# A fused audio tower (blur, attention, mixture of experts): blur moved to matrix products, attention in float32 on pairs of batches, pipeline reordered and unrolled

**Profile.** One profiled execution on the slowest core, in us unless ns is written; L12 is line 12 of the kernel. 1 busy time (PEld: TensorE's weight loads), 2 busy tenths in 40 slices (PEclk: granted clock), 3 DMA queues, 4 the chain that ended last, 5 costly groups with the idle time before them and its releaser, 6 DMA issues.

```text
span 195.3 us, 2813 instructions
## 1 busy us (share of the span) xinstructions
PE 151.7 (78%) x674; PEld 85.0 (44%) x674; DVE 146.3 (75%) x522; ACT 101.2 (52%) x177; POOL 83.2 (43%) x85
## 2 busy tenths in 40 slices
PE   0095907992779988967999899989999749959942
PEld 0033504951554636443745465464464436422401
DVE  6694889799999999799655967977886584372531
ACT  0201903514493687566538876876885854441420
POOL 8354492079914725563520460253253244005270
PEclk9999995768585999999759999999999985975995
DMA  4995690330004500660271048019009205605401
GB/s 124 180 228 90 177 237 14 109 107 0 0 2 103 115 2 8 128 114 0 71 152 27 0 90 155 0 42 202 0 3 196 49 3 126 119 3 146 86 10 27
DMA packets 16629, 15.86 MB, mean 81 GB/s; under 512 B 6946, under 2 KB 11552, under 8 KB 16618
## 3 DMA queue, kind: packets, MB, share of 16 engines
q1 hardware_dynamic: 15626, 14.81, 33.6%
q0 software_dynamic: 368, 0.82, 2.8%
q10 hardware_dynamic: 624, 0.10, 0.4%
HBM read 12.73 MB, written 1.18 MB: 71 GB/s over the span
## 4 chain that ended last, share of the span: by engine, by line
DVE 22%; PE 22%; DMA 13%; issue 9%; SPq 1%; POOLq 1%; POOL 1%; DVEq 0%
DMA w_bc<-w_dram 11%; PE expert L894 6%; PE hidden L882 5%; DVE yw L632 4%; PE hidden L883 3%; DVE which L740 2%; DMA w_dram<-w_t 2%; PE values L1027 2%; PE small L987 2%; DVE w_sb L765 2%; DVE split L676 2%; PE mixed L1006 2%; DVE gap L738 1%; DVE best L733 1%; DVE xh L843 1%
## 5 line engine op out<-in xcount | busy, mean ns | idle before, releaser
L498 ACT ACTIVATE g_sb<-hidden,b_f 128x512 f32<-128x512 f32 x64 | 41.4, 684 | 34.6 <-PE hidden L883 34.4
L894 PE MATMUL expert<-g_sb,w_sb 128*64 128x512 f32 x128 | 38.2, 678 | 1.7 <-DVE yw L632 1.6
L882 PE MATMUL hidden<-x2t,w_hi 128*128 128x512 f32 x64 | 32.2, 503 | 0.1
L632 DVE SCALAR_TENSOR_TENSOR yw<-expert,b_sb,w_bc 128x512 f32<-128x512 f32 x32 | 23.7, 746 | 10.3 <-PE expert L894 5.3
L450 POOL TENSOR_TENSOR y<-yw 128x512 f32<-128x512 f32 x8 | 10.2, 1273 | 48.1 <-DVE yw L632 48.1
L883 PE MATMUL hidden<-x2t,w_lo 128*128 128x512 f32 x64 | 27.6, 431 | 0.0
L901 PE MATMUL expert<-mask,ident 128*128 128x512 bf16 x48 | 15.2, 473 | 9.7 <-DVE y_all L860 9.7
L882 PEld LDWEIGHTS hidden<-x2t,w_hi 128*128 128x128 f32 x64 | 13.3, 209 | 20.0 <-issue 15.8
L905 PE MATMUL turned<-ident,split 128*128 128x128 f32 x64 | 11.4, 305 | 13.6 <-DVE split L680 13.6
L453 POOL TENSOR_TENSOR y<-y,yw 128x512 f32<-128x512 f32 x8 | 10.3, 1291 | 14.8 <-DVE yw L632 14.8
L905 PEld LDWEIGHTS turned<-ident,split 128*128 128x128 f32 x64 | 7.3, 150 | 21.1 <-DVE split L680 16.3
(11 more groups left out here) (111 smaller groups left out, 308.1 us busy)
## 6 DMA issues: line engine op xcount, KB each, us to landing
w_bc<-w_dram SPq DMA_DIRECT2D x16, 512.0 KB, 6.0
x_sb<-in_x SPq DMA_DIRECT2D x3, 672.0 KB, 6.8
y_all<-y_all SPq DMA_DIRECT2D x6, 224.0 KB, 2.7
out<-h_all SPq DMA_DIRECT2D x8, 128.0 KB, 3.0
w_sb<-in_L_ffn_W POOLq DMA_DIRECT2D x3, 256.0 KB, 5.2
x_sb<-in_x SPq DMA_DIRECT2D x1, 560.0 KB
x_sb<-in_x SPq DMA_DIRECT2D x1, 336.0 KB, 5.5
x_sb<-in_x SPq DMA_DIRECT2D x3, 90.0 KB, 7.7
```

Source lines behind the costliest of these rows:

```text
L498: nc.scalar.activation(g_sb[e][:], hidden[e % 2][:], ACT.Gelu, bias=b1_f[:, e:e + 1]).then_inc(g_ready, 1)
L632: V.scalar_tensor_tensor(out=yw[p][:], in0=expert[p % 2][:], scalar=b2_sb[:, p:p + 1], in1=w_bc[c.parity][:, p], op0=ALU.add, op1=ALU.mult ...
L882: MM(hidden[e % 2][:], w1_hi[:, e], x2, start=True, stop=False)
L894: last = MM(expert[p % 2][half * C:(half + 1) * C], w2_sb[:, e], g_sb[e][:], start=True, stop=True)
```

**Starting point.**

| what | before |
|---|---|
| time, median of 3 runs | 196.96 us (194.42 to 197.12) |
| span of the profiled execution | 195.3 us |
| TensorE busy | 151.7 us, 78% |
| VectorE busy | 146.3 us, 75% |
| ScalarE busy | 101.2 us, 52% |
| GpSimd busy | 83.2 us, 43% |
| data moved | 15.86 MB, mean 81 GB/s |
| chain that ended last: w_bc read back from memory | 11% of the span |

**Task.**

```python
def tok(x, taps):
    x = max_pool_same(x, 2, 1)            # neighbours in time
    x = conv1d(x, taps, 'SAME')           # three taps, each channel alone
    return max_pool_same(x, 2, 2)         # 256 -> 128 time steps

def attn(x):                              # per batch, 128 x 64
    Q, K, V = x @ Wq + bq, x @ Wk + bk, x @ Wv + bv
    return softmax(causal(Q @ K.T / 8)) @ V

def ffn(x):
    xn = layernorm(x) * gamma + beta
    top_vals, top_idx = top_k(xn @ Wr + br, 2)
    w = softmax(top_vals)                 # scattered to eight columns, w_full
    return sum(w_full[e] * (gelu(xn @ W1[e] + b1[e]) @ W2[e] + b2[e]) for e in range(8))

h = tok(x, taps)
h = h + attn(layernorm(h))
h = h + ffn(layernorm(h))
```

**Change tried.**

- The blur is three banded 128x128 float32 matrices made from the taps; four products for each group of batches give the even and odd outputs. The transfers that shift rows, the 4-term arithmetic on GpSimd and VectorE, and the five-row load of the first group are gone.
- The first normalisation stays float32 (no split into two terms). Two batches share the 128 partitions (64 channels each), and the weights of Q, K and V are block diagonal, so a tile is two transposes, two 256-column products and two 128-column ones. The scores of two batches use the two halves of the partitions.
- The first layer norm's moments of a tile are taken in the step ahead of its projection, no longer by groups in the first steps. Subtract and multiply are one VectorE instruction for each batch.
- All eight first products of the experts (`up`) and their activations run in the step of "route", on two sets of `g_sb`; the second products (`down`) run in the next step.
- All steps are written out (12 of them, no loop). VectorE's order within a step is another, as is TensorE's.
- The expert weights' second term, folded with gamma, is made on VectorE; the weights' loads are issued later from GpSimd's queue.

```diff
+            def blur_group(g):
+                lo, hi = GROUPS[g]
+                width = (hi - lo) * C
+                even, odd = (hidden, expert, hidden, expert, expert)[g]
+                y_even = y_all[:, 0, lo:hi].rearrange("p b c -> p (b c)")
+                y_odd = y_all[:, 1, lo:hi].rearrange("p b c -> p (b c)")
+                pe.wait_ge(y_ready, g + 1)
...
+                MM(even[:, 0:width], blur[:, 0], y_odd, start=True, stop=False)
+                MM(even[:, 0:width], blur[:, 1], y_even, start=False, stop=True).then_inc(z_done, 1)
+                MM(odd[:, 0:width], blur[:, 2], y_even, start=True, stop=False)
+                MM(odd[:, 0:width], blur[:, 1], y_odd, start=False, stop=True).then_inc(z_done, 1)
```

VectorE's step after the change, in its order:

```diff
+            def step(k):
+                p, t, r, d, o = k, k - 1, k - 2, k - 3, k - 4
...
+                if live(o):
+                    dve.wait_ge(closed, o + 1)
+                    V.tensor_tensor(o_part[:], pair_halves[:, :, 0], batches(h2_all, o), ALU.add).then_inc(o_step, 1)
+                    dve.wait_ge(o_step, o + 1)
+                    V.tensor_tensor(batches(h2_all, o), pair_halves[:, :, 1], o_part[:], ALU.add).then_inc(o_ready, 1)
+                if live(p + 1) and k >= 1:
+                    moments_1(p + 1)
+                    normalise_1(p + 1)
+                if live(r):
+                    dve.wait_ge(lg_done, r + 1)
...
+                if live(d):
+                    combine(d, 0)
+                if live(r):
...
+                        last = V.max(best[:, j], lg[:, j])
...
+                    V.tensor_tensor(gap[:, :, 0], best[:, :, 0], best[:, :, 1], ALU.subtract)
+                    V.tensor_tensor(gap[:, :, 1], best[:, :, 1], best[:, :, 0], ALU.subtract).then_inc(gap_ready, 1)
+                if live(p):
+                    dve.wait_ge(v_done, p + 1)
...
+                if live(r):
...
+                        last = V.max_index(which[:, j], best[:, j], lg[:, j])
...
+                if live(d):
+                    combine(d, 1)
...
+                if live(t):
+                    dve.wait_ge(attn_done, t + 1)
+                    V.reciprocal(rsum[:], mixed[:].rearrange("p (j c) -> p j c", j=J)[:, :, C]).then_inc(rsum_ready, 1)
+                    dve.wait_ge(rsum_ready, t + 1)
+                    for j in range(J):
+                        last = V.scalar_tensor_tensor(out=h2_all[:, J * t + j], in0=mixed[:, j * T:j * T + C],
+                                                      scalar=rsum[:, j:j + 1], in1=h_all[:, J * t + j],
+                                                      op0=ALU.mult, op1=ALU.add)
+                    last.then_inc(h2_ready, 1)
...
+                        last = V.bn_stats(stats2[:, j], h2_all[:, J * t + j])
...
+                        last = V.bn_aggr(mom2[:, j], stats2[:, j])
...
+                    V.tensor_scalar(ve2[:], mom2[:, :, 1], 1.0 + EPS, EPS * EPS, ALU.mult, ALU.add).then_inc(ve2_ready, 1)
+                if live(r):
+                    dve.wait_ge(tanh_ready, r + 1)
...
+                    V.tensor_tensor(w_sb[:].rearrange("p e j -> p j e"), hot_w[:, :, 0], hot_w[:, :, 1],
+                                    ALU.add).then_inc(w_sb_ready, 1)
+                if live(d):
+                    combine(d, 2)
+                if live(t):
+                    dve.wait_ge(rstd2_ready, t + 1)
+                    for j in range(J):
+                        last = V.tensor_scalar(xh2[:, j], h2_all[:, J * t + j], mom2[:, j, 0:1], rstd2[:, j:j + 1],
+                                               ALU.subtract, ALU.mult)
+                    last.then_inc(xh2_ready, 1)
...
+                    V.tensor_copy(split2[:, :, 0].bitcast(F32R), xh2[:]).then_inc(hi2_ready, 1)
...
+                    V.tensor_tensor(split2[:, :, 1], xh2[:], split2[:, :, 0], ALU.subtract).then_inc(split2_ready, 1)
+                if live(r):
+                    dve.wait_ge(w_turned, r + 1)
...
+                    V.tensor_scalar(w_t[:], turned[0:E * J, 0:T], 0.5, None, ALU.mult).then_inc(w_t_ready, 1)
+                if live(p):
+                    dve.wait_ge(scores_done, p + 1)
+                    V.tensor_reduce(top[p % 2][:].rearrange("p (s i) -> p s i", s=2),
...
+                if live(d):
+                    combine(d, 3)
...
+                if k < 3:
+                    pool_z(k + 2)
```

More of the change, by code:

```diff
@@ L319, in _ @@
[L319 to L325, removed]
@@ L346, in step @@
[L346 to L353, removed]
+            load_group(0)
+            sp.dma_start(x_sb[T - 1:T, :, 0:2], rows[T - 1:T]).then_inc(x_ends, 16)
@@ new lines, in _ @@
+            sp.dma_start(x_sb[T - 1:T, :, 2], rows[T - 1:T, :, 1]).then_inc(x_ends, 16)
+            for g in range(1, len(GROUPS)):
+                load_group(g)
+            def step(k):
+                r, o = k - 2, k - 4
+                if live(o):
+                    sp.wait_ge(o_ready, o + 1)
+                    sp.dma_start(out[J * o:J * (o + 1)].rearrange("j t c -> t j c"),
+                                 batches(h2_all, o)).then_inc(stored, 16)
+                if live(r):
+                    i, turns = r % 2, r // 2 + 1
+                    sp.wait_ge(w_t_ready, r + 1)
+                    sp.dma_start(w_dram[i].rearrange("(a t) -> a t", t=T), w_t[:]).then_inc(w_spilled[i], 16)
+                    sp.wait_ge(w_spilled[i], 16 * turns)
@@ L484, in _ @@
+            for k in range(STEPS):
+                step(k)
         @block.scalar
@@ new lines, in step @@
+                if live(r):
+                    gelu(r, 0)
+                    gelu(r, 1)
+                    act.wait_ge(gap_ready, r + 1)
+                    nc.scalar.activation(tanh_gap[:], gap[:], ACT.Tanh, scale=0.5).then_inc(tanh_ready, 1)
+                    for e in range(2, E):
+                        gelu(r, e)
+                        if k == 2 and e == 3:
+                            copy_even(4)
+            copy_even(0)
+            for k in range(STEPS):
+                step(k)
@@ new lines, in moments_1, with normalise_1 @@
+                dve.wait_ge(mom1_ready, n + 1)
+                V.tensor_scalar(ve1[:], mom1[:, :, 1], EPS, None, ALU.add).then_inc(ve1_ready, 1)
+            def normalise_1(n):
+                dve.wait_ge(rstd1_ready, n + 1)
+                if n >= 1:
+                    dve.wait_ge(x1_turned, n)
+                for j in range(J):
+                    last = V.tensor_scalar(xh1[:, j % 2, j // 2], h_all[:, J * n + j], mom1[:, j, 0:1], rstd1[:, j:j + 1],
+                                           ALU.subtract, ALU.mult)
+                last.then_inc(xh1_ready, 1)
@@ L767, in step @@
-                if peeled == 2:
-                    add_terms(3)
-                if close and not routing_first:
-                    combine(close, 3)
-                if route:
-                    c = route
-                    dve.wait_ge(w_turned, c.count())
-                    if c.has_before(1):
-                        dve.wait_ge(w_spilled[1 - c.parity], c.turns(16, back=1))
-                    V.tensor_copy(w_t[:], turned[0:E * J, 0:T]).then_inc(w_t_ready, 1)
-                if close and routing_first:
-                    for p in range(PAIRS):
-                        combine(close, p)
@@ L868, in _ @@
+            normalise_1(0)
+            for k in range(STEPS):
+                step(k)
         @block.tensor
@@ L870, in _ @@
             MM = nc.tensor.matmul
-            def up(c, e):
-                if not c.has_before(1) and e == 0:
-                    pe.wait_ge(ffn_w_ready, 1)
-                pe.wait_ge(x2t_ready, c.count())
-                if e >= 2:
-                    pe.wait_ge(g_ready, c.count(E, e - 1))
-                elif c.has_before(1):
-                    pe.wait_ge(g_ready, c.count(E, E - 1 + e, back=1))
-                x2 = x2t[c.parity][:]
-                MM(hidden[e % 2][:], w1_hi[:, e], x2, start=True, stop=False)
-                MM(hidden[e % 2][:], w1_lo[:, e], x2, start=False, stop=True).then_inc(hidden_done, 1)
@@ new lines, in up @@
+            def up(r, e):
+                if r == 0 and e == 0:
+                    pe.wait_ge(ffn_w_ready, 1)
+                pe.wait_ge(x2t_ready, r + 1)
+                if r == 0 and e == 0:
+                    pe.wait_ge(h_ready, 3)
+                if E * r + e >= 2:
+                    pe.wait_ge(g_ready, E * r + e - 1)
+                MM(hidden[e % 2][:], w1_hi[:, e], x2t[r % 2][:], start=True, stop=False)
+                MM(hidden[e % 2][:], w1_lo[:, e], x2t[r % 2][:], start=False, stop=True).then_inc(hidden_done, 1)
@@ L951, in step @@
-                if project:
-                    c = project
-                    pe.wait_ge(x1t_ready, c.count())
-                    if not c.has_before(1):
-                        pe.wait_ge(attn_w_ready, 1)
-                    else:
-                        pe.wait_ge(probs_ready, c.count(J, back=1))
```

(84 more changed lines are left out.)

930 lines of the change are left out of this document (327 added, 603 removed).

**Estimate beforehand.** The prediction took a loop through the routing weights, their transfer plus VectorE's series, as the bound, not an engine. Start 52, six turns 121, last turn 15 and tail 18 gave 206 us; it predicted 205 us, 194 to 216.

**After the run.** Change in run time: +6.5%.

The changed kernel takes 207.63 us (median of 5 runs, 205.44 to 208.01) against 196.65 us for the kernel before (5 runs beside them, 194.42 to 197.12): ratio 1.0655, 95% interval 1.0561 to 1.0749. The span of the profiled execution is 203.6 us against 195.3.

The account below looks back on a forecast made before the run.

Parts of the forecast that it names:

- The forecast turn: Time from one w_t to the next in steady state: about 20.2 us after the change, against 15.85 us before.
- VectorE's part from the first combine to w_t: VectorE's work in each turn: 6.6 + 2.5 + 1.2 + 0.6 - 1.2 + 1.5 = about 11.2 us, against 6.63 before.
- 1.5 us of new waits for GpSimd: Estimated waits in VectorE's part of the loop, as GpSimd's additions and reciprocal root now stand between: 1.5 us.
- the one loop: Routing weights go to memory and back, 8.95 us from w_t to first combine, then VectorE works 6.63 us to next w_t.
- The prediction's rival: Reordered loop hides the moved block as TensorE waits vanish: period near 15.9 us, about 180 us; faster by over 2% 0.12.
- The start: Before the first w_t: no shifting transfers, multiply-add chains or first split on VectorE; w_t at 52 us instead of 58.0.
- The forecast for seven turns: First w_t to last: six full turns give 121 us, a last one without attention about 15.
- The end: After the last w_t: shortens from about 21 to about 18 us, as all eight hidden products are done earlier.

**Why the prediction was right.**

**What sets the time in both kernels.** A turn is the time from one copy of the routing weights (w_t) to the next. The main cause of the slowdown is the order on VectorE: the rewrite puts the attention block (reciprocal to variance, 2.3 us) and the second normalisation with its split (2.7 us) between the first combine of one tile and w_t of the next. Before, both stood behind w_t and filled the wait for the weights' transfer. In the turns in which the kernel before waited for that transfer, VectorE's series from the first combine to w_t grew from 6.63 to 9.27 us and the turn from 15.85 to 18.74. Over all six turns with attention the mean grew less, from 17.05 to 18.60 us, since three of the old ones were already longer, with VectorE busy for 17.0 and 16.0 us of two and TensorE for 18.4 us of the third. The proof is the kernel before with the attention block alone moved ahead of w_t: 210.05 us, ratio 1.0928 (1.0825 to 1.1032), its mean turn 19.68 us. And in the changed kernel, with nine short instructions of that series left out per tile, the mean of the six turns fell from 18.60 to 17.40 us and the ratio from 1.0655 to 1.0469. What isn't shown is the changed kernel with the old order on all engines and the old speed: moving blocks back on VectorE alone gave ratios of 1.0568, 1.1024 and 1.2248. The rows say why: w_t then waited 2.56 us for its transpose in TensorE's new order, and with the attention block moved back too, GpSimd's new order made two additions wait for that block.

**Time, direction and range.** The prediction said 205 us, in a range of 194 to 216, and slower by over 2% with a chance of 0.74; measured were 207.63 us, ratio 1.0655. Part of the nearness is luck, as the sum at the end of this section shows.

**The turn.** The forecast turn was 20.2 us, with VectorE's part from the first combine to w_t at 11.2. Measured were 18.05 to 19.11 us and 9.27: right in mechanism, too large by 1.6 us in the mean turn and by 1.9 in VectorE's part. The prediction took 15.85 us as the old turn, which holds for the later ones only; its sum builds on the parts of that turn (8.95 and 6.63), and they were read rightly. The term that was mis-sized is "1.5 us of new waits for GpSimd". The waits were for the most part not new but moved. Beside an addition on GpSimd (123.89 to 125.17) the subtraction `gap` lasted 1.07 us in the kernel before, and it ended with the addition. In the changed kernel it is 0.17 us, and instead the four normalising pieces last 1.98 us beside the addition that starts at 110.44; with w_t put ahead of them, and so clear of it, they last 0.97. Without that term the sum gives 9.7. The Trainium skill, "SBUF — State Buffer", section "SBUF: two separate sides", says that VectorE, in its 2-port modes or with two SBUF inputs against a GpSimd instruction that reads SBUF, and GpSimd lock one pair of ports for a whole instruction, and that the other one waits. These durations agree with it.

**One loop or two.** The prediction took the transfer of the weights as the one loop. It is one of two. Without reading the weights back in the loop the turns at a mean granted clock of 0.91 stayed at 18.4 to 18.9 us, and at 1.00 they were 17.2 to 16.1; the mean turn fell by about 1 us only. The other loop runs from the same series on VectorE over the fourth combine, the sum on GpSimd, the closing transposes and TensorE's fixed order to the next logits. That the forecast held all the same fits both loops sharing the part that grew. It would have misled a forecast for a faster transfer: the kernel without the read back still took 197.59 us, ratio 1.0214 (1.0115 to 1.0313), with a first w_t 6.8 us late.

**The rival.** The prediction's rival was that the reordered loop would hide the block after all, in about 180 us. That needed slack between the first combine and w_t. VectorE's rows have none there: in the changed kernel, from 122.62 us (first combine) to 131.89 (w_t), instruction follows instruction, and the only slack is the 1.0 us of the normalising beside GpSimd's addition.

**The start.** The forecast had the first w_t at 52 us; it came at 56.6, 1.4 us earlier than before and not 6. The shifts and chains of the blur are gone, but its last group of products stands on TensorE ahead of the first transpose of the weights. In the timeline of TensorE:

```profile
51.61 1.36 PE L611 MATMUL expert<-y_all,blur 128*128 128x512 f32 x2
52.80 1.02 PE L612 MATMUL expert<-y_all,blur 128*128 128x512 f32 x2
53.66 1.02 PE L613 MATMUL expert<-y_all,blur 128*128 128x512 f32 x2
54.52 1.02 PE L614 MATMUL expert<-y_all,blur 128*128 128x512 f32 x2
...
56.30 0.27 PE L735 MATMUL turned<-ident,w_sb 128*32 128x128 f32 x1
```

The blur holds the engine for about 3.9 us (51.61 to 55.54), and w_t waited 3.30 us for the transpose. With the transpose moved to a place ahead of these products on TensorE, and the sum that it turns moved up on VectorE, the first w_t started at 52.9 us. I priced what left VectorE and not what came to TensorE.

**The turns together and the end.** The forecast for seven turns was 136 us, measured were 125.5, since each turn was put too long (above). The end was put at 18 us and took 21.5: the first combine of the last tile waited 5.57 us for the transfer, and the later ones 1.50 and 0.96 us for TensorE, whose granted clock was low there (0.67 in the mean from 185 to 196 us and 0.50 from 196 on). Doing the hidden products earlier didn't shorten it (20.9 us before), as the transfer and the second products that follow it are still there. So the total was near in part by luck: an overestimated turn (+10.5) met a start (-4.6) and an end (-3.5) that were underestimated.

**What to carry to other kernels.**

Find the loop that sets a pipeline's turn and write down what lies between its landmarks in each engine's order; a block that moves from the wait to the working part can cost its full length every turn. Moving the attention block of 2.3 us, with its own wait of 0.8 us, lengthened the old kernel's mean turn by 2.6 us. Work that a rewrite removes elsewhere doesn't pay for that where it isn't on the loop: here VectorE lost 26.6 us of work and the kernel still became slower, at a ratio of 1.0655. Take the old turn from all turns and not from one, as other limits can hold in the early ones (15.85 us in one turn, 17.05 in the mean). Look for the second loop through the same part before putting a price on removing a wait.

The orders of the engines are fitted to each other. Changing one alone can cost more than it frees: of three reorderings of VectorE alone one was not to be told from the changed kernel (ratio 1.0568) and two were slower (1.1024 and 1.2248). In the slowest, GpSimd's root had stayed ahead of two additions and held them up.

**What the runs showed of the hardware.**

- Without reading the weights back, two turns with nearly the same instructions took 18.57 us at a mean granted clock of 0.91 and 17.16 at 1.00. With it, turns took 18.74 us at 0.82 and 19.11 at 1.00, so there the clock didn't order them.
- In the changed kernel's turn at 0.82, products ran at the low level (1.2 GHz) right behind TensorE's 4.39 us of waiting for the sum: the next `down` took 1.98 us (118.40), where others took 1.08. In the turns from 94.04 and from 131.89 the same wait was 2.04 us, the clock stayed at 1.00 (2.4 GHz), and `down` took 1.08.
- One kernel can run at two speeds on one core. With the weights' path early on both engines it took 195.58 us at a mean granted clock of 0.927 and 209.15 to 209.37 us at 0.841 to 0.843. Why it took one or the other isn't known; nor is it shown that the clock is the cause and not a companion.
- ScalarE loads a table twice a turn, 1.28 us each, ahead of the exponentials and ahead of the Gelu, in the changed kernel. The Trainium skill, "ScalarE: Activation LUTs", section "What ACT_TABLE_LOAD costs", gives about 1283 ns for a load, and 2.66 us for a whole switch with a drain. The rows agree on the load and not on the switch: the activation before ends at 95.77 us, the load starts at 95.78, and the next activation at 97.08, so a switch with work waiting cost 1.3 us here.
